# Attention scores as streams of whole 512-column banks, queries and keys packed

## The edit

Queries and keys of a group share the 128 rows of one projection (2 x 4 heads x 16) instead of each filling 128 rows with 4 heads padded to 32: 12 projections and stores of split parts instead of 24. One stack load per pair reads from the shared block; the number of stack loads stays 12 for a group. Row and column scores are no longer made unit by unit with 384 columns to a bank: two units of 768 columns fill three banks of 512 (pieces of 512, 256 + 256 and 512), each stream has a ring of three banks (2 to 4 and 5 to 7), and VectorE's maximum and ScalarE's exponential take one bank of 512 columns each time. The mask is no longer added by VectorE from a strip of f32: TensorE adds it, a matmul of the identity with a bf16 diagonal of -1e30 that accumulates 128 columns on each row unit. VectorE takes plain maxima of the bank, and one more small operation joins the two partial maxima of a unit. LEAD is 48 banks, which are 32 units again.

```diff
-LEAD = 32
-SUM_STEP, SPREAD_STEP = 5, 14
+UNITS = 24 * B * AG
+BANKS = UNITS * S // CH
+GB = BANKS // (B * AG)
+LEAD = 48
+TURN, SUM_STEP, SPREAD_STEP = 3, 8, 20
+QI = 2 * AG
+ITEMS = QI + TB
...
+def pieces(c):
+
+    u, half = 2 * (c // 3), S - CH
+    return (((u, 0, CH, 0),), ((u, CH, S, 0), (u + 1, 0, half, half)), ((u + 1, half, S, 0),))[c % 3]
...
-def wide_bank(item):
-    return 4 + 2 * (SLOT[item] % 2)
-
-
-def item_bank(item):
-    return item % 6 if item < 18 else (item - 18) % 4
+def wide_bank(kind, n, half=0):
+    return 5 + SLOT[kind, n, half] % 3
...
-        split_rows = nc.dram_tensor("split_rows", [B * AG, 2, 3, P, S], BF16, kind="Internal").ap()
+        split_rows = nc.dram_tensor("split_rows", [B * AG, 3, P, S], BF16, kind="Internal").ap()
...
             def store_split(G):
-                for n in range(4 * G, 4 * G + 4):
+                for n in (2 * G, 2 * G + 1):
                     sp.wait_ge(part3, n + 1)
-                    half, w = n // 2 % 2, n % 2
-                    sp.dma_start(split_rows[G, w].rearrange("j p n -> p j n")[:, :, half * HALF:(half + 1) * HALF],
+                    half = n % 2
+                    sp.dma_start(split_rows[G].rearrange("j p n -> p j n")[:, :, half * HALF:(half + 1) * HALF],
                                  parts[:, n % 4]).then_inc(split_out[n % 4], 16)
...
             store_split(0)
-            for G in range(1, B * AG):
+            for G in range(1, AG):
                 store_split(G)
-                if G <= 3:
-                    load_stacks(G - 1)
+                load_stacks(G - 1)
+            load_stacks(AG - 1)
+            for G in range(AG, B * AG):
+                store_split(G)
             load_maxima(0)
...
-            def row_maximum(u):
-                i, s, bank = u // 4 % TB, u % 4, wide_bank(("row", u))
-                mask = strip[:, (5 - i) * P:(5 - i) * P + S] if i else strip0[:]
-                dve.wait_ge(s_ps, u + 1)
-                if u >= 2:
-                    dve.wait_ge(s_max, u - 1)
-                v.tensor_tensor_reduce(out=masked[:, u % 2].rearrange("p (a b) -> p a b", a=2), in0=ps[:, bank:bank + 2, 0:HALF],
-                                       in1=mask.rearrange("p (a b) -> p a b", a=2), scale=1.0, scalar=-3.0e38,
-                                       op0=ALU.add, op1=ALU.max, accum_out=mxv[:, i, s:s + 1]).then_inc(s_max, 1)
+            def row_maximum(c):
+                k, x = c % GB // 3, ps[:, wide_bank("row", c)]
+                at = (4 * k, 4 * k + 1, 4 * k + 3)[c % 3]
+                dve.wait_ge(s_ps, c + 1)
+                if c % 3 == 1:
+                    v.tensor_reduce(mxh[:, at:at + 2], x.rearrange("p (a b) -> p a b", a=2), AX.X, ALU.max).then_inc(s_max, 1)
+                else:
+                    v.tensor_reduce(mxh[:, at:at + 1], x, AX.X, ALU.max).then_inc(s_max, 1)
...
+                h2 = mxh[:].rearrange("p (q s k) -> p q s k", q=TB, s=4)
+                link(v.tensor_tensor(mxv[:], h2[:, :, :, 0], h2[:, :, :, 1], ALU.max))
...
-            def exponentials(u, half):
-                act.wait_ge(st_ps, 2 * u + half + 1)
-                sc_.activation(pbuf[:, u % NPB, half * HALF:(half + 1) * HALF], ps[:, 2 + half, 0:HALF],
+            def exponentials(c):
+                act.wait_ge(st_ps, c + 1)
+                at = c * CH % (NPB * S)
+                sc_.activation(pbuf.rearrange("p a b -> p (a b)")[:, at:at + CH], ps[:, 2 + c % 3, :],
                                ACT.Exp).then_inc(p_sb, 1)
...
+            def row_scores(c):
+
+                if c % GB == 0:
+                    pe.wait_ge(ld_stack[c // GB % 3], 12 * 16 * (c // GB // 3 + 1))
+                wide_free("row", c)
+                for u, lo, hi, at in pieces(c):
+                    G, i, s = u // 24, u // 4 % TB, u % 4
+                    o = ps[:, wide_bank("row", c), at:at + hi - lo]
+                    diag = lo <= i * P < hi
+                    last = mm(o, stackQ[0:SK, G % 3, s, i * P:(i + 1) * P], stackK[0:SK, G % 3, s, lo:hi],
+                              start=True, stop=not diag)
+                    if diag:
+                        last = mm(o[:, i * P - lo:(i + 1) * P - lo], identb[:], (negd0 if i == 0 else negd)[:],
+                                  start=False, stop=True)
                 last.then_inc(s_ps, 1)
...
-            def column_scores(u, half):
-
-                G, kj, s = u // 24, u // 4 % TB, u % 4
-                if u >= 1:
-                    pe.wait_ge(p_sb, 2 * u + half - 1)
-                mm(ps[:, 2 + half, 0:HALF], stackK[0:SK + 3, G % 3, s, kj * P:(kj + 1) * P],
-                   stackQ[0:SK + 3, G % 3, s, half * HALF:(half + 1) * HALF], start=True, stop=True).then_inc(st_ps, 1)
+            def column_scores(c):
+
+                if c % GB == 0:
+                    pe.wait_ge(m_rows, 48 * (c // GB + 1))
+                if c >= 3:
+                    pe.wait_ge(p_sb, c - 2)
+                for u, lo, hi, at in pieces(c):
+                    G, kj, s = u // 24, u // 4 % TB, u % 4
+                    last = mm(ps[:, 2 + c % 3, at:at + hi - lo], stackK[0:SK + 3, G % 3, s, kj * P:(kj + 1) * P],
+                              stackQ[0:SK + 3, G % 3, s, lo:hi], start=True, stop=True)
+                last.then_inc(st_ps, 1)
...
-            for item in range(18):
+            for item in range(ITEMS):
                 project(item)
-            pe.wait_ge(qkv_sb, 18)
-            for n in range(LEAD):
-                row_scores(n)
-                if n < 18:
-                    project(18 + n)
-                if n == 25:
+            for c in range(LEAD):
+                row_scores(c)
+                if c % 3 == 2 and c // 3 < ITEMS:
+                    project(ITEMS + c // 3)
+                if c == GB + TURN:
                     turn_maxima(0)
-            pe.wait_ge(qkv_sb, 36)
-            for u in range(24 * B * AG):
-                G, n = divmod(u, 24)
-                if n == 0:
-                    pe.wait_ge(m_rows, 48 * (G + 1))
-                column_scores(u, 0)
-                if u >= 5 and u % 2 == 1:
-                    values((u - 4) // 24, (u - 4) % 24 // 4, u // 2 % 2)
+            pe.wait_ge(qkv_sb, 2 * ITEMS)
+            for c in range(BANKS):
+                G, n = divmod(c, GB)
+                column_scores(c)
+                if c >= 8 and c % 3 == 2:
+                    values((c - 8) // 6, c // 3 % 2)
                 if G >= 1 and n == SUM_STEP:
                     sums(G - 1)
                 if G >= 1 and n == SPREAD_STEP:
                     spread(G - 1)
-                if u + LEAD < 24 * B * AG:
-                    row_scores(u + LEAD)
-                if (u + LEAD) % 24 == 1 and u + LEAD <= 24 * B * AG + 1:
-                    turn_maxima((u + LEAD) // 24 - 1)
-                column_scores(u, 1)
+                if c + LEAD < BANKS:
+                    row_scores(c + LEAD)
+                if group_turned(c) is not None:
+                    turn_maxima(group_turned(c))
```

More of the change, by code:

```diff
@@ L75, in text_tile, with group_turned @@
     return (j // (NTT // B)) * TB + TI + j % (NTT // B)
+def pieces(c):
+    u, half = 2 * (c // 3), S - CH
+    return (((u, 0, CH, 0),), ((u, CH, S, 0), (u + 1, 0, half, half)), ((u + 1, half, S, 0),))[c % 3]
 def wide_slots():
     order = []
-    for step in range(-LEAD, 24 * B * AG):
-        G, n = divmod(step, 24)
+    for step in range(-LEAD, BANKS):
+        G, n = divmod(step, GB)
         if G >= 1 and n == SUM_STEP:
-            order.append(("sum", G - 1))
+            order.append(("sum", G - 1, 0))
         if G >= 1 and n == SPREAD_STEP:
[L86 to L91, removed]
+            order += [("spread", G - 1, 0), ("spread", G - 1, 1)]
+        if step + LEAD < BANKS:
+            order.append(("row", step + LEAD, 0))
+        if group_turned(step) is not None:
+            order.append(("max", group_turned(step), 0))
+    return order + [("sum", B * AG - 1, 0), ("spread", B * AG - 1, 0), ("spread", B * AG - 1, 1)]
+def group_turned(step):
+    G, n = divmod(step + LEAD - TURN, GB)
+    return G - 1 if n == 0 and 1 <= G <= B * AG else None
 WIDE = wide_slots()
 SLOT = {item: k for k, item in enumerate(WIDE)}
-def wide_bank(item):
-    return 4 + 2 * (SLOT[item] % 2)
-def item_bank(item):
-    return item % 6 if item < 18 else (item - 18) % 4
+def wide_bank(kind, n, half=0):
+    return 5 + SLOT[kind, n, half] % 3
 def ln_chunks(k):
@@ L261, in build @@
         iota8 = sb("iota8", [P, T, E0])
-        wq0 = view(arena2, 0, [3, 384])
-        wq1 = view(arena2, 1152, [3, 384], rows=DT + 1)
+        wq0 = view(arena2, 0, [2, 384])
+        wq1 = view(arena2, 1152, [2, 384], rows=DT + 1)
         va = view(arena2, 2304, [T, 384])
@@ L451, in _ @@
             sp.wait_ge(y_ps, NS)
-            for k in range(3):
+            for k in range(2):
                 load(wq0[:, k], a["w_qkv"][k, 0:P], ld_qkv)
@@ L600, in _ @@
                 if k == 2:
```

(60 more changed lines are left out.)

137 lines of the change are left out of this document (66 added, 71 removed).

## What the kernel has to compute

```python
qkv = (x @ w_qkv + b_qkv).reshape(b, n, 3, h, d)          # b=2, n=768, h=12, d=16
q, k, v = qkv[:, :, 0], qkv[:, :, 1], qkv[:, :, 2]
attn = jnp.einsum('bihd,bjhd->bhij', q, k) * scale[None, :, None, None]
mask = jnp.zeros((n, n), dtype=bool).at[1:, 1:].set(jnp.eye(n - 1, dtype=bool))
attn = jnp.where(mask[None, None], -jnp.inf, attn)
attn = jax.nn.softmax(attn, axis=-1)
out = jnp.einsum('bhij,bjhd->bihd', attn, v).reshape(b, n, c)
return out @ w_proj + b_proj
```

## Baseline

| | before |
|---|---|
| time, median of 3 (lowest to highest) | 1099.32 us (1093.71 to 1100.5) |
| profiled execution: time, span | 1099.41 us, 1097.6 us |
| granted clock, whole span | 0.876 |
| TensorE matmul busy, whole span | 917.6 us (84%) |
| VectorE, ScalarE, GpSimd busy | 485.4, 318.1, 293.8 us |
| first projection of queries and keys (L1594) starts | 486.34 us |
| first row scores (L1616), first column scores (L1631) start | 514.9, 582.1 us |
| last column scores start | 794.4 us |
| TensorE busy from 486 to 806 us | 285.56 us of 320 |
| granted clock there | 0.86 |

### One profiled run, no edit

The page is one execution under the profiler, slowest core; times in us unless marked ns, Lnnn a source line. Parts: engine busy times, 40 slices in busy tenths (PEclk is TensorE's granted clock), DMA queues, the critical chain, the costliest instruction groups (busy, mean ns, idle before and its releaser), DMA issues.

```text
span 1097.6 us, 14506 instructions
## 1 busy us (share of the span) xinstructions
PE 917.6 (84%) x5060; PEld 607.7 (55%) x5061; DVE 485.4 (44%) x1196; ACT 318.1 (29%) x702; POOL 293.8 (27%) x392
## 2 busy tenths in 40 slices
PE   2755997996999999978889999998889608999993
PEld 1153665674777777554442333333274508999993
DVE  6968266120111111553477666562058981222220
ACT  0000443211222222223305666566613002212210
POOL 7771001062000000543211222222222112443532
PEclk9855798786999999888668999899789958999998
DMA  8400930011111110317910220200016012666751
GB/s 194 149 3 9 295 86 1 1 63 42 33 36 32 36 36 26 105 35 162 170 54 2 45 45 2 44 2 2 1 53 231 1 35 73 197 214 178 225 151 16
DMA packets 74612, 84.64 MB, mean 77 GB/s; under 512 B 12399, under 2 KB 67874, under 8 KB 72504
## 3 DMA queue, kind: packets, MB, share of 16 engines
q1 hardware_dynamic: 64952, 71.15, 23.3%
q0 software_dynamic: 9600, 12.69, 5.0%
HBM read 63.06 MB, written 20.64 MB: 76 GB/s over the span
## 4 chain that ended last, share of the span: by engine, by line
PE 59%; DVE 12%; POOL 10%; issue 7%; ACT 5%; DMA 4%; SPq 1%; DVEq 0%; ACTq 0%; POOLq 0%
PE ps L1774 9%; PE ps L1523 6%; PE ps L1784 5%; PE ps L1631 5%; PE ps L1643 5%; PE ps L1504 4%; PE ps L1505 4%; PE ps L1616 4%; POOL arena L553 3%; ACT arena L1284 3%; POOL arena L547 2%; DVE tidx L1100 2%; DVE tval L1099 2%; POOL sorted_x L578 2%; DVE arena L1102 2%
## 5 line engine op out<-in xcount | busy, mean ns | idle before, releaser
L1284 ACT ACTIVATE arena<-ps 128x384 f32<-128x384 f32 x288 | 130.4, 491 | 105.8 <-PE ps L1631 102.2
L1049 DVE CUSTOM_DVE_ANT_0 masked<-ps,strip 128x768 bf16<-128x768 f32 x144 | 133.6, 955 | 51.0 <-PE ps L1616 50.5
L1774 PE MATMUL ps<-arena 64*128 64x192 f32 x1152 | 100.1, 330 | 1.6 <-ACT arena L1321 1.6
L983 DVE COPY arena<-ps 128x768 f32<-128x768 f32 x31 | 29.7, 958 | 161.9 <-PE ps L1514 161.9
L1631 PE MATMUL ps<-arena 99*128 99x384 bf16 x288 | 87.4, 351 | 16.2 <-ACT arena L1284 10.2
L1774 PEld LDWEIGHTS ps<-arena 64*128 64x128 f32 x1152 | 95.4, 190 | 5.6 <-issue 3.5
L1616 PE MATMUL ps<-arena 96*128 96x384 bf16 x288 | 80.5, 367 | 13.8 <-DVE mxv L1049 8.6
L626 POOL TENSOR_SCALAR_AFFINE_SELECT arena<-arena 128x128 f32<-128x128 f32 (+1 forms) x144 | 42.2, 293 | 186.1 <-ACT arena L1284 185.5
L594 POOL DMA_INDIRECT arena<-sorted_y,slots x24 | 23.0, 958 | 196.8 <-DMA sorted_y<-arena 189.9
L668 POOL DMA_INDIRECT out<-arena,slot_id x32 | 46.1, 1441 | 100.3 <-DVE arena L1139 92.7
L1631 PEld LDWEIGHTS ps<-arena 99*128 99x128 bf16 x288 | 27.5, 100 | 78.3 <-ACT arena L1284 70.0
(11 more groups left out here) (303 smaller groups left out, 1494.7 us busy)
## 6 DMA issues: line engine op xcount, KB each, us to landing
arena<-in_expert_up SPq DMA_DIRECT2D x16, 1152.0 KB, 5.2
arena<-in_expert_down SPq DMA_DIRECT2D x16, 576.0 KB, 7.2
split_rows<-arena SPq DMA_DIRECT2D x24, 288.0 KB, 2.8
arena<-split_rows SPq DMA_DIRECT2D x72, 96.0 KB, 3.9
arena<-in_down SPq DMA_DIRECT2D x9, 576.0 KB
arena<-in_up SPq DMA_DIRECT2D x9, 384.0 KB
sorted_x<-zero SPq DMA_DIRECT2D x1, 2976.0 KB, 16.6
arena<-sorted_x SPq DMA_DIRECT2D x31, 96.0 KB, 1.9
```

The source lines that it names most:

```text
L1049: v.tensor_tensor_reduce(out=masked[:, u % 2].rearrange("p (a b) -> p a b", a=2), in0=ps[:, bank:bank + 2, 0:HALF], in1=mask.rearrange("p ...
L1284: sc_.activation(pbuf[:, u % NPB, half * HALF:(half + 1) * HALF], ps[:, 2 + half, 0:HALF], ACT.Exp).then_inc(p_sb, 1)
L1774: last = mm(ps[:, 2 * (u % 2) + hf, k * CAP:(k + 1) * CAP], ew[rows, e % 3, w], xgT[rows, e % 2, c], start=(c == 0), stop=(c == 2))
```

## A guess before measuring

TensorE was taken to bound attention's first part; in the loop neither ScalarE nor VectorE was full and TensorE waited for exponentials. Gains of 20 + 17 + 6 = 43 us off 1099 gave 1057 us, range 1036 to 1080.

## On the chip

New time over old: 0.9491, so faster.

The kernel after takes 1043.41 us, median of 4 runs (1039.45 to 1047.2), against 1099.91 us for the kernel before (1093.71 to 1103.8): a ratio of 0.9491, 95% interval 0.9429 to 0.9553. The profiled execution took 1039.45 us, with a span of 1037.7 us and a granted clock of 0.891 (before: span 1097.6 us, 0.876).

What follows compares the result with a forecast made beforehand.

Steps and rivals of the forecast that it cites:

- the three places of the gain: Attention: 20 us ahead of the loop, 17 us in the loop's 56 pairs, 6 us in the last 16 pairs.
- TensorE waits for an exponential, and three banks remove most of it: Steady loop: with two column banks TensorE waits up to 0.43 us at a time; three banks per stream remove most.
- About 0.2 us in a pair for the diagonal matmuls, net 17 us in the loop: Loop: diagonal matmuls cost about 0.2 us a pair; net gain 0.3 to 0.4 us in each of 56 pairs, 17 us.
- 0.4 us for each of the last 16 pairs, 6 us: Last 16 pairs, without row scores: ScalarE and TensorE run in turn; 0.4 us gained in each, 6 us.
- I keep 20 of 28 us ahead of the loop: Ahead of the loop: about 25 us less TensorE projection work and a shorter 3.25 us stack wait; 20 of 28 kept.
- the wait for the first stacks: Start of attention: the 3.25 us wait was to shrink because packing halves the stored split bytes.
- The strongest way to a slower kernel: Diagonal costs 0.4 us a pair, ring brings nothing, loop clock stays 0.50: about 1114 us; slower by over 1%: chance 0.04.

## Review

### Why the prediction was right, and which term was too small

Forecast were 1057 us and a range of 1036 to 1080; 1043.41 us was measured. The direction, the range and the three places of the gain were right; the sum of 43 us off was too small against 56.5. The largest miss is one term, the last stretch, 11.6 us short; the loop was 6.9 us short. By its pieces attention became 63.8 us shorter; the profiled run also began it 6.2 us later than the kernel before, which is no effect of the change.

Four pieces of attention are spoken of: the head (first projection to first row scores), the fill (to the first column scores), the loop (both streams, to the last row scores) and the last stretch (column scores alone). A pair is two units of 768 columns of scores; a ring is the set of PSUM banks that a stream fills in turn, and with two banks TensorE may be two ahead of its reader, with three three.

**Main cause.** Rings of three banks in each of the two streams between TensorE and its partners, where the old kernel had two slots in each. Of 63.8 us that attention lost in the two traces, packing queries and keys gives 23.0 (head 28.6 to 20.8 us, fill 67.2 to 52.0, with the packing alone on the old kernel) and leaves the loop (166.7 us) and the last stretch (50.3) about as they were. The streams give 41.4 (loop 141.2, last stretch 34.4). With every instruction of the new kernel kept and TensorE merely held to two banks in both rings, the loop is back at 164.1 us, the last stretch at 47.1, and the time at 1092.43 us; a group of the loop then takes 35.0 us at a granted clock of 1.00, against 30.7, so the clock does not explain it. In the loop it is the depth: banks of 384 columns instead of 512, with three banks, cost 2.0 us. In the last stretch depth and width share it: from two banks of 384 for the column scores to three it fell from 45.0 to 40.3 us, and with three of 512 to 34.4. One thing is argued and not shown: the old row scores had two slots of 768 columns, as many columns as three banks of 512, so what three banks give there can only be that they are handed back in smaller parts, and the old slots were not tried in the new kernel.

**"TensorE waits for an exponential, and three banks remove most of it": right.** With the old kernel's ring for the column scores, two banks of 384 columns, put into the new kernel beside three row banks of 384, the loop takes 158.8 us against 143.2 with three and three, 15.6 us for this ring. The other ring matters too. In the new kernel with banks of 512, cutting only the row scores' ring to two takes the loop to 162.4 us, cutting only the column scores' ring to 151.3, against 141.2 with three each, and cutting both to 164.1: the costs do not add. Matmuls of both streams and of the values stand in one order on TensorE: a row matmul that waits 0.16 us for a maximum holds up the column matmul behind it. The Trainium skill says on its page "PSUM — Partial Sum Buffer", section "Engine vs sequencer instructions", that matmuls start and complete in program order. The trace with the row ring at two agrees: the column matmul starts 0.21 us behind the row matmul that had waited. How the old loop's excess divides between its two streams is not told by these runs.

**"About 0.2 us in a pair for the diagonal matmuls, net 17 us in the loop": 23.9 measured.** Without those matmuls the loop is 4.7 us shorter over its 56 pairs, 0.08 us a pair and not 0.2. That makes up for most of the missing 7 us. The rest of the step held: an exponential of 512 columns took 600 ns, as forecast, and maxima of 512 columns follow each other at 0.60 us, so VectorE needs about what it did. In the middle of the loop TensorE is busy 30.37 of 30.68 us, and since taking those matmuls away shortens the loop, it is the bound now.

**"0.4 us for each of the last 16 pairs, 6 us": 17.6 measured, the term that was too small.** I took the wait shown, 0.42 us a pair, as all there was to win. Three things came together, and that wait was about one of them. First, the clock: for about 20 us of the old stretch TensorE ran at 1.2 GHz and a pair took 3.34 us instead of 2.35. With the old column ring of two banks of 384 in the new kernel, at a granted clock of 1.00 all through, the stretch took 45.0 us instead of 52.0, though a pair at full clock took no less, 2.41 us. Second, the third bank: 40.3 us instead of 45.0, at full clock 2.03 us a pair, a gain of 0.38, just under the wait shown. Third, the width, to which I had given nothing here: 34.4 us instead of 40.3. With three banks of 384 ScalarE did four exponentials in 1.64 us and still waited 0.39 us a pair for TensorE; with three of 512 it did twelve exponentials without a stop in 6.34 us, about 1.6 us a pair. With two banks of 512 a pair took 2.24 us, so the pair falls with the columns that the ring holds: 2.41, 2.24, 2.03 and 1.6 us with 768, 1024, 1152 and 1536. The page "TensorE: Matmul & The Clock Gate" of the Trainium skill, section "A second HAM failure mode: psum-queue depth-cycling", says that a TensorE that idles briefly between groups of matmuls while it goes round its banks can swing between the two clocks. The traces agree in part: with the column ring at two banks of 512 the stretch had a mean granted clock of 0.85 (47.0 us), but with both rings at two banks of 384, TensorE busy for 35.5 of 45.1 us, it stayed at 1.00, so the fall does not always come. What made the difference is not shown.

**"I keep 20 of 28 us ahead of the loop": 22.3 measured, so close by luck.** Head and fill fell from 95.8 to 73.5 us. The 8 us that I held back stood for the row scores that stay and for the diagonal. In fact packing alone gave 23.0 us, the streams gave 6.8 more in the fill, which I had not forecast, and the queue took some 8 back: the change also moved 12 stack loads ahead of the second batch's stores, ScalarE waited 13.49 us for a free buffer and TensorE 11.44 us in consequence. I read the diff's new order and gave it no price. With the old order put back in the new kernel, the fill takes 45.2 us instead of 52.8, and ScalarE's wait is 5.97 us. And the wait for the first stacks did not shrink but grew from 3.25 to 4.88 us (5.0 with the packing alone), in a head that was 7.9 us shorter: less work ahead of a transfer leaves more of it uncovered.

**The strongest way to a slower kernel,** diagonal matmuls that cost 0.4 us a pair, a ring that brings nothing and a loop at half clock, did not come: 0.08 us a pair, a ring that carries the gain, and a clock of 0.99 in the loop.

### What to carry to other kernels

Where one engine feeds another through PSUM and both are seen waiting in turn, count the banks in the ring before the instructions: three banks of 512 columns in each stream instead of two were worth 49 us of 1092, with the same instructions. Price such a ring by what the partner needs at the least, and not by the wait alone. In the last stretch the third bank was worth 0.38 us a pair at 384 columns and about 0.64 at 512, where the waits shown were near 0.5 in both; the floor was the time that the partner needs for a pair, and it was reached with three banks of 512 (1.6 us) but not with three of 384 (2.03 against 1.64). And when a change halves the transfers, look at what order it leaves them in: a store that frees a buffer belongs ahead of loads that nobody waits for yet, which was some 8 us here.

### What the runs showed of the hardware beyond that

- The matmul of 128 bf16 columns that adds the diagonal is nearly free: the loop became 0.042 us shorter for each one taken out, although its rows in the groups by line give it 228 ns.
- With the same code ahead of attention, its first projection started at 485.7 to 487.6 us in five profiled runs of the new kernel's variants and at 492.1 to 492.8 in the new kernel and three others, with nothing between. The cause was not looked for; differences of about 6 us between single runs of this kernel say nothing by themselves.
- A DMA queue's order can hold back compute far from it: with 24 loads ahead of six stores, a DMA share of 0.96 in the hole and 13.49 us of ScalarE waiting, TensorE came to a stop although it waited for no transfer itself.
